# Linear attention between two graph layers: keys by values in two products a tile, the features' sum by VectorE, and work moved across the stages' borders

## The chip, the cores and the metric

One core of a Trainium2 chip runs the whole program in one launch. The metric is the device time of an execution in microseconds (us); the median of three executions stands for a kernel. TensorE (PE, with its weight loads PEld), VectorE (DVE), ScalarE (ACT) and GpSimd (POOL) compute, each in the order of its own instructions; SyncE (SP) and GpSimd issue transfers (DMA). Engines wait for each other by semaphores only.

## The reference, cut to what matters

```python
xn = layernorm(x)                                   # 1250 x 1024
x = x + gnn(xn, src, dst, ...) + mix(xn, w_qkv, w_out, b_out, proj)
x = x + ffn(layernorm(x))

def mix(x):                                         # 16 heads of 64, 256 features each
    q, k, v = split(x @ w_qkv)                      # 1250 x 64 a head
    feature = lambda y: exp(y @ proj - max(y @ proj, axis=-1))
    q_, k_ = feature(q), feature(k)                 # 1250 x 256
    kv = k_.T @ v                                   # 256 x 64
    k_sum = k_.sum(rows)                            # 256
    return (q_ @ kv) / (q_ @ k_sum + 1e-6) @ w_out + b_out
```

`gnn` is two graph layers (`sage0`, `sage1`): a mean over neighbours and a dense product each.

## The kernel before

The stages run one after the other: nodes, sage0, attention, sage1, tail. Each is a block with one instruction list per engine; a barrier of all engines closes it. To keep float32's precision, each operand is split into a high and a low float32r part, and a product is three: high by high, high by low, low by high (`exact_product`, L139).

The attention stage takes the heads in eight pairs (`HP`), and the 1250 rows in ten tiles of 125 (`NT`), two tiles to a step (`STEPS`). A pair has two halves. In the key half TensorE projects a key tile (`project`), VectorE takes the row maxima (`maximum`, L1455), ScalarE the exponentials (`features`, L1323) into one of two buffers `feat`; GpSimd splits even tiles into `k_hi` and all tiles into `k_lo` (`split_k`, L1269), ScalarE makes the odd `k_hi` (`odd_top`); TensorE multiplies them by the values into `ps_kv` (`add_kv`, L1585): six products a tile, values high by keys high, low by high, high by low, for two heads. The values have 66 columns (`VW`): 64 of the head, a column of ones that makes the features' sum `k_sum`, one blank. In the query half the query tiles go the same way as far as the features, which TensorE turns (`turn_q`, L1605); `turn_kv` (L1597) turns the finished `ps_kv` by four transposes, ScalarE and VectorE split it (`keep_kv`), and `multiply` (L1614) makes numerator and denominator of two query tiles.

The order is written out by hand in each engine's `pair` (TensorE L1652, ScalarE L1386, VectorE L1489, GpSimd's loop L1289, SP's L1214). Between the steps TensorE makes the query weights' product of this pair and the key product of the next (`gemm`, `some`), so it has always something to do. `multiply` of the last two steps of a pair lies in the next pair's key half, so there GpSimd finishes three outputs as well (`split_att`: product, high copy, low part, into a single buffer that SP stores; the high copy waits for the last store to land). In the last pair `fill` (L1635) begins sage1's first product into the same two PSUM banks.

SP issues the loads and stores of the stage in one order: the next pair's weights, projections and values, then the stores of the last three steps, the next key weights, the first two steps' stores. GpSimd, last of all, issues the first two slabs of the adjacency for sage1 (L1314, by `spread_dma`, two transfers each); the other three are issued in sage1.

At the start of the stage TensorE multiplies the three column tiles of the first key weights (`gemm("k", 0, ...)`, 72 products, L1701), with weights that sage0 has split already (`next_hi`, `next_lo`); `keep` copies the result out of PSUM.

Of the kernel before, what the change touches and what calls it, by code (L numbers as in the profile page):

```python
# [6 lines left out]
F32 = mybir.dt.float32  # L7
# [725 lines left out]
def stage_sage0(nc, space, before, w_neigh, w_self, bias, ffn_w1T, ffn_w2T, xT_hi, xT_lo, adj, adj_dram, wide, inv_col,  # L733
                ident, ones_r, unit_w, hT_hi_dram, hT_lo_dram, w1T_dram, w2T_dram, w_next):
# [4 lines left out]
    with ExitStack() as stack:  # L739
# [21 lines left out]
        ps_p = [m.bank(f"ps_p{i}") for i in range(2)]  # L761
# [29 lines left out]
        next_hi_ready = m.sem("next_hi_ready")  # L791
        f_in = m.sem("f_in")
# [124 lines left out]
        def _(dve):  # L917
# [54 lines left out]
            for f in range(NF_PAN):  # L972
# [26 lines left out]
                if f == NF_PAN - 1:  # L999
                    dve.wait_ge(next_hi_ready, 1)  # L1000
                    nc.vector.tensor_tensor(next_lo, next_raw, next_hi.bitcast(F32), ALU.subtract)
# [18 lines left out]
        def _(pe):  # L1020
# [30 lines left out]
            for f in range(NF_PAN):  # L1051
# [46 lines left out]
def stage_attention(nc, space, before, w_qkv, proj, xT_hi, xT_lo, ident, v_dram, oT_hi_dram, oT_lo_dram,  # L1098
                    hT_hi_dram, hT_lo_dram, next_raw, w_next, wn_hi, wn_lo, p_parts, v_out, h_out, k_first, adj,
                    adj_dram):  # L1100
# [5 lines left out]
    with ExitStack() as stack:  # L1106
# [12 lines left out]
        kvT = space.sb("kvT", [VW, 2 * NF], F32)  # L1119
# [5 lines left out]
        v_hi = space.sb("v_hi", [P, NT, 2, VW], F32R)  # L1125
        v_lo = space.sb("v_lo", [P, NT, 2, VW], F32R)
# [6 lines left out]
        ps_g = [m.psum(f"ps_g{i}", [P, BANK]) for i in range(2)]  # L1133
# [26 lines left out]
        k_ready = m.sem("k_ready")  # L1160
        kv_added = m.sem("kv_added")
# [27 lines left out]
        def _(sp):  # L1189
# [47 lines left out]
            for s in (2, 3, 4):  # L1237
                store(HP - 1, s)
            for c in range(CT):
                sp.wait_ge(h_in[c], 32)  # L1240

        @block.gpsimd
        def _(pool):
# [17 lines left out]
            def split_v(hp):  # L1261
                pool.wait_ge(raw_in["v"], hp * 16 + 16)
                pool.wait_ge(kv_added, hp * NT + 2)
                nc.gpsimd.tensor_copy(v_hi[0:M, :, :, 0:HD], raw_v[0:M, :, :, :]).then_inc(v_hi_ready, 1)  # L1264
                pool.wait_ge(v_hi_ready, hp + 1)
                nc.gpsimd.tensor_tensor(v_lo[0:M, :, :, 0:HD], raw_v[0:M, :, :, :], v_hi[0:M, :, :, 0:HD].bitcast(F32),
# [18 lines left out]
            pool.wait_ge(blank, 2)  # L1285
# [25 lines left out]
            pool.wait_ge(z_done, HP * 2 * NT)  # L1311
            pool.wait_ge(g_done["q"], HP * CT)
            for i in range(ADJ_EARLY):
                spread_dma(pool, adj[:, i, :, :].bitcast(F32), adj_dram[:, :, 2 * i * M:2 * (i + 1) * M], adj_in[i])  # L1314

        @block.scalar
        def _(act):
# [5 lines left out]
            def features(hp, t, i):  # L1323

                act.wait_ge(max_ready, hp * (2 * NT) + (i + 1))
                if i < NT:
                    act.wait_ge(k_ready, hp * NT + (t + 1))
                    if t < 2:
                        act.wait_ge(q_turned, hp * NT + (t + 1))
                else:  # L1330
                    act.wait_ge(q_turned, hp * NT + (t + 1))
                    if t < 2:
                        act.wait_ge(k_ready, hp * NT + (NT + 2))
# [1290 lines left out]
```

## Time and profile before

| What | Value |
|---|---|
| three executions | 1481.17, 1478.74, 1475.42 us; median 1478.74 |
| the profiled execution | 1474.94 us, its span 1473.1 us, mean granted clock 0.989 |
| TensorE busy | 1409.8 us, 96% of the span |
| VectorE, ScalarE, GpSimd busy | 753.0 (51%), 605.8 (41%), 311.5 (21%) us |
| features, L1335 | 320 instructions, 479 ns each |
| maxima, L1457 | 160, 683 ns each |
| `k_lo`, L1278 | 80, 1373 ns each |

Sage0 ends and attention begins at about 481 us of the span, sage1 begins at about 973 us. The page's slices show TensorE at nine tenths or more nearly everywhere; its granted clock is at full but for the slices around 973 us.

In the rows below a timeline row has its start (us), its length (us), engine, line, operation, output<-inputs, shapes and how many instructions were merged; in brackets the idle time of the engine before it and what ended that. POOLq and SPq are the issues of transfers. A row of windows has the stretch, its length, and for PE, PEld, DVE, ACT and POOL the busy us with the number of instructions, then the granted clock as a share of full speed, the DMA engines' busy share and GB/s. Recorded lengths of neighbouring instructions on one engine overlap, so the time one takes in a stream is the distance of starts.

### The profile page before, as it was taken

How to read it: one execution, taken by the hardware profiler on the slowest of the kernel's cores; microseconds unless marked ns; L12 is line 12 of the kernel's file. 1: busy time of each engine (PE TensorE's matmuls, PEld its weight loads, DVE VectorE, ACT ScalarE, POOL GpSimd, SP SyncE). 2: the span in 40 equal slices, each digit the busy share in tenths (PEclk: the TensorE clock that was granted, in tenths of full speed). 3: DMA queues.
4: the chain of work that ended last, by engine and by line, in shares of the span. 5: the costliest groups of instructions: out<-in, count | busy, mean ns of one | idle time of the engine just before them, and what ended most of it. 6: DMA issues, size and time to landing. Idle time of an engine off the chain costs nothing. (4 is left out here: it accounts for less than half of the span.)

```text
span 1473.1 us, 25239 instructions
## 1 busy us (share of the span) xinstructions
PE 1409.8 (96%) x9776; PEld 1338.7 (91%) x9778; DVE 753.0 (51%) x1523; ACT 605.8 (41%) x1334; POOL 311.5 (21%) x349
## 2 busy tenths in 40 slices
PE   6999999999999899999999999859999999999996
PEld 5899999999999899999999999859999999977774
DVE  7687562131413366766766766612231223267787
ACT  3388421121322466766766766511111212214444
POOL 2011000000000337448358356220000000000012
PEclk9999999999999999999999999979999999999999
DMA  9241632232413502212212203666031222473313
GB/s 241 46 100 34 214 108 77 78 107 73 141 56 103 147 8 82 64 33 82 61 36 82 61 18 125 216 174 175 22 97 32 85 70 60 131 224 99 84 57 112
DMA packets 138930, 140.39 MB, mean 95 GB/s; under 512 B 41177, under 2 KB 126083, under 8 KB 138446
## 3 DMA queue, kind: packets, MB, share of 16 engines
q1 hardware_dynamic: 133707, 119.93, 27.7%
q0 software_dynamic: 5120, 19.06, 4.5%
q8 instruction: 68, 1.11, 0.3%
q14 instruction: 35, 0.29, 0.1%
HBM read 94.77 MB, written 44.19 MB: 94 GB/s over the span
## 5 line engine op out<-in xcount | busy, mean ns | idle before, releaser
L1335 ACT ACTIVATE att_feat<-att_ps_z,att_neg_max 125x256 f32<-125x256 f32 x320 | 132.9, 479 | 98.5 <-DVE att_neg_max L1457 52.3
L1457 DVE TENSOR_REDUCE att_neg_max<-att_ps_z 125x2 f32<-125x512 f32 x160 | 103.3, 683 | 55.1 <-PE att_ps_z L1582 54.1
L1278 POOL TENSOR_TENSOR att_k_lo<-att_feat,att_k_hi 125x512 fp32r<-125x512 f32 x80 | 108.4, 1373 | 5.2 <-ACT att_k_hi L1344 2.0
L1933 PE MATMUL sage_ps_a<-late_p,late_adj 125*125 125x256 f32 x400 | 96.5, 281 | 0.0
L1935 PE MATMUL sage_ps_a<-late_p,late_adj 125*125 125x256 f32 x400 | 96.4, 281 | 0.0
L1847 ACT ACTIVATE sage_mean<-sage_ps_a,all_inv_col 125x256 f32<-125x256 f32 x40 | 19.0, 476 | 183.0 <-PE sage_ps_a L1935 183.0
L144 PE MATMUL sage_ps_p<-late_wn_hi,turned_hi 128*125 128x256 f32 x272 | 77.4, 285 | 15.5 <-DVEq L1907 15.5
L144 PE MATMUL sage_ps_s<-late_ws_hi,turned_hi 128*125 128x256 f32 x320 | 90.0, 281 | 1.8 <-DVE sage_mid L1894 1.4
L144 PE MATMUL sage_ps_p<-graph_wide_hi,turned_hi 128*125 128x256 f32 x320 | 89.8, 281 | 0.7 <-PEq L157 0.7
L145 PE MATMUL sage_ps_p<-graph_wide_lo,turned_hi 128*125 128x256 f32 x320 | 89.8, 281 | 0.0
L145 PE MATMUL sage_ps_s<-late_ws_lo,turned_hi 128*125 128x256 f32 x320 | 89.8, 281 | 0.0
L146 PE MATMUL sage_ps_s<-late_ws_hi,turned_lo 128*125 128x256 f32 x320 | 89.7, 280 | 0.0
L146 PE MATMUL sage_ps_p<-graph_wide_hi,turned_lo 128*125 128x256 f32 x320 | 89.7, 280 | 0.0
L1079 PE MATMUL sage_ps_n<-graph_adj,sage_p_lo 125*128 125x418 f32 (+1 forms) x240 | 84.5, 352 | 0.0
L1077 PE MATMUL sage_ps_n<-graph_adj,sage_p_hi 125*128 125x418 f32 (+1 forms) x240 | 84.5, 352 | 0.0
L1264 POOL CAST att_v_hi<-att_raw_v 125x1280 fp32r<-125x1280 f32 x8 | 10.1, 1262 | 344.7 <-DMA att_raw_v<-v 338.9
L1889 DVE TENSOR_TENSOR sage_mean<-sage_mean,sage_x_in 125x256 f32<-125x256 f32 x40 | 17.1, 426 | 128.3 <-ACT sage_mean L1847 128.2
L145 PE MATMUL sage_ps_p<-late_wn_lo,turned_hi 128*125 128x256 f32 x272 | 76.9, 283 | 0.0
L146 PE MATMUL sage_ps_p<-late_wn_hi,turned_lo 128*125 128x256 f32 x272 | 76.9, 283 | 0.0
L1933 PEld LDWEIGHTS sage_ps_a<-late_p,late_adj 125*125 125x125 f32 x400 | 74.3, 186 | 0.0
L1935 PEld LDWEIGHTS sage_ps_a<-late_p,late_adj 125*125 125x125 f32 x400 | 74.3, 186 | 0.0
L1479 DVE TENSOR_TENSOR att_qf_lo<-att_ps_t,att_qf_hi 128x500 fp32r<-128x500 f32 x80 | 51.2, 674 | 37.9 <-ACT att_qf_hi L1369 37.9
(334 smaller groups left out, 4500.8 us busy)
## 6 DMA issues: line engine op xcount, KB each, us to landing
sage_raw_f<-in_L_ffn_w SPq DMA_DIRECT2D x16, 512.0 KB, 4.1
adj_dram<-graph_adj SPq DMA_DIRECT2D x1, 5468.8 KB
late_adj<-adj_dram POOLq DMA_DIRECT2D x5, 1093.8 KB, 9.1
att_raw_v<-v SPq DMA_DIRECT2D x8, 625.0 KB
oT_hi<-att_att_hi SPq DMA_DIRECT2D x40, 125.0 KB, 1.7
oT_lo<-att_att_lo SPq DMA_DIRECT2D x40, 125.0 KB, 1.9
sage_x_in<-in_x SPq DMA_DIRECT2D x40, 125.0 KB
mid<-sage_mid SPq DMA_DIRECT2D x40, 125.0 KB
```

The lines of the kernel that those rows point to most:

```text
L144: pe.matmul(out, lh, rh, start=first, stop=False)
L145: pe.matmul(out, lh, rl, start=False, stop=False)
L146: last = pe.matmul(out, ll, rh, start=False, stop=final)
L1077: pe.matmul(ps_n[t][:, 0:WIDTH[t]], p_hi[0:M, a, at], adj[0:M, a, cols(t)], start=(a == 0), stop=False)
L1079: last = pe.matmul(ps_n[t][:, 0:WIDTH[t]], p_lo[0:M, a, at], adj[0:M, a, cols(t)], start=False, stop=(a == NT - 1))
L1278: nc.gpsimd.tensor_tensor(k_lo[0:M, t % 2, :], feat[0:M, t % 2, :], k_hi[0:M, t % 2, :].bitcast(F32), ALU.subtract).then_inc(k_ready, 1)
L1335: last = nc.scalar.activation(feat[0:M, t % 2, h * NF:(h + 1) * NF], ps_z[t % 2][0:M, h * NF:(h + 1) * NF], ACT.Exp, bias=neg_max[0:M, t % ...
L1457: nc.vector.tensor_reduce(neg_max[0:M, t % 2, :], ps_z[t % 2][0:M, :].rearrange("p (h f) -> p h f", h=2), AX_X, ALU.max, negate=True).then ...
L1479: nc.vector.tensor_tensor(qf_lo[:, n % 2, :, half(t)], ps_t[t % 2][:, 0:4 * M].rearrange("p (c n) -> p c n", n=M), qf_hi[:, n % 2, :, half ...
L1847: nc.scalar.activation(mean[0:M, t % 2, :], ps_a[t % 2][0:M, 0:PW], ACT.Copy, scale=inv_col[0:M, t:t + 1]).then_inc(mean_ready, 1)
L1933: pe.matmul(ps_a[t % 2][0:M, 0:PW], adj[0:M, t // 2, a, of(t)], p_hi[a], start=(a == 0), stop=False)
L1935: last = pe.matmul(ps_a[t % 2][0:M, 0:PW], adj[0:M, t // 2, a, of(t)], p_lo[a], start=False, stop=(a == NT - 1))
```

## The change

- `add_kv`: values high and low stand side by side in one tile `v` (128 columns), so one product per head gives both by `k_hi`, and a second gives values high by `k_lo`: four products instead of six.
- The column of ones is gone. VectorE adds the key features tile by tile (`add_k`, ten a pair) in PSUM (`ps_t[0]`), the last one into `k_sum`. It adds nine in the key half and the tenth between the first two maxima of the query half. `features` waits for the add that read its buffer.
- `turn_kv`: four products of the 128-row `kvT` with `pick` (two unit matrices, one above the other, so high and low rows are summed) and four products of `k_sum` with a column of ones, in float32, take the place of four transposes. `pick` is written once at the start of attention, after the stores of sage0 (`h_out`).
- The first key tile's product moves to the end of sage0; two PSUM banks are kept over all later stages.
- At the start, ScalarE and VectorE take `keep` between the splits. VectorE's split of `wk` moves: the first from ahead of pair 0 into it, the others from behind step 3's `keep` to ahead of its maxima.
- SP loads sage1's first weights (`next_raw`) in pair 2 instead of at the start, and issues the first two adjacency slabs behind its last stores, in GpSimd's place.
- `fill`'s first tile comes after `multiply(0)` in the last pair, and its fourth tile around `multiply(3)`.

```diff
# sage0, TensorE's end
+            pe.wait_ge(next_ready, 1)
+            for k in range(KC):
+                out = ps_p[1][:, 0:WIDTH[0]]
+                pe.matmul(out, next_hi[:, k, :], xT_hi[:, k, cols(0)], start=(k == 0), stop=False)
+                pe.matmul(out, next_hi[:, k, :], xT_lo[:, k, cols(0)], start=False, stop=False)
+                pe.matmul(out, next_lo[:, k, :], xT_hi[:, k, cols(0)], start=False, stop=(k == KC - 1))
# attention, SP
-            sp.dma_start(next_raw[:, :, :], panel(w_next, 0, PW)).then_inc(next_in, 16)
             for hp in range(HP):
+                if hp == 2:
+                    sp.dma_start(next_raw[:, :, :], panel(w_next, 0, PW)).then_inc(next_in, 16)
...
             for s in (2, 3, 4):
                 store(HP - 1, s)
+            sp.wait_ge(z_done, HP * 2 * NT)
+            for i in range(ADJ_EARLY):
+                spread_dma(sp, adj[:, i, :, :].bitcast(F32), adj_dram[:, :, 2 * i * M:2 * (i + 1) * M], adj_in[i])
# GpSimd, its end
-            pool.wait_ge(z_done, HP * 2 * NT)
-            pool.wait_ge(g_done["q"], HP * CT)
-            for i in range(ADJ_EARLY):
-                spread_dma(pool, ...)
# ScalarE, features
                     if t < 2:
                         act.wait_ge(q_turned, hp * NT + (t + 1))
+                    else:
+                        act.wait_ge(k_summed, hp * NT + (t - 1))
# VectorE
+            def add_k(hp, t):
+                dve.wait_ge(feat_ready, hp * (2 * NT) + (t + 3))
...
+                to = k_sum if t == NT - 1 else ps_t[0]
+                if t == 0:
+                    nc.vector.tensor_copy(to[0:M, :], feat[0:M, 0, :]).then_inc(k_summed, 1)
+                else:
+                    nc.vector.tensor_tensor(to[0:M, :], ps_t[0][0:M, :], feat[0:M, t % 2, :], ALU.add).then_inc(k_summed, 1)
...
                 for s in range(STEPS):
+                    if s == 3 and not last:
+                        split_w("k", hp + 1)
                     maximum(hp, 2 * s, 2 * s)
                     maximum(hp, 2 * s + 1, 2 * s + 1)
                     if hp and s < 3:
                         invert(hp - 1, 2 + s)
+                    add_k(hp, 2 * s)
                     if s in KEEP:
                         keep("q", hp, KEEP[s])
-                    if s == 3 and hp and not last:
-                        split_w("k", hp + 1)
+                    if s < STEPS - 1:
+                        add_k(hp, 2 * s + 1)
                 for s in range(STEPS):
                     maximum(hp, 2 * s, NT + 2 * s)
+                    if s == 0:
+                        add_k(hp, NT - 1)
# TensorE, add_kv and turn_kv
+                for h in range(2):
+                    at = slice(h * NF, (h + 1) * NF)
+                    pe.matmul(ps_kv[:, at], v[0:M, t, h, :], k_hi[0:M, t % 2, at], ...)
+                pe.wait_ge(k_ready, hp * NT + (t + 3))
+                for h in range(2):
+                    at = slice(h * NF, (h + 1) * NF)
+                    last = pe.matmul(ps_kv[0:HD, at], v[0:M, t, h, 0:HD], k_lo[0:M, t % 2, at], ...)
...
                 for f in range(4):
-                    last = pe.transpose(ps_o[:, f * VW:(f + 1) * VW], kvT[:, f * P:(f + 1) * P], ident[0:VW, 0:VW])
+                    part = slice(f * P, (f + 1) * P)
+                    pe.matmul(ps_o[:, f * VW:f * VW + HD], kvT[:, part], pick[:, 0:HD], start=True, stop=True)
+                    last = pe.matmul(ps_o[:, f * VW + HD:(f + 1) * VW], k_sum[0:M, part], pick[0:M, HD:VW], ...)
```

## Rows read from the trace of the kernel before

**Rows 1.** Windows over the two halves of pair 1: start:end length, busy us per engine.
```profile
553.20:581.00 27.80, 27.68 (x191) 26.89 (x190) 16.81 (x22) 18.17 (x42) 23.16 (x26) 1.00 0.38 108
581.00:609.00 28.00, 28.00 (x200) 27.71 (x200) 21.31 (x33) 19.89 (x51) 8.79 (x10) 1.00 0.03 11
```

**Rows 2.** Timeline of TensorE, its three waits: start us, length, [idle before <- releaser].
```profile
482.19 0.46 PE L1567 MATMUL att_ps_g<-turned_hi,graph_wide_hi 128*128 128x418 f32 x1 [4.18 <-PEq L1700]
...
927.67 0.38 PE L1646 MATMUL att_ps_g<-late_wn_hi,turned_hi 128*125 128x256 f32 x1 [2.19 <-DVE late_wn_lo L1526]
...
973.84 0.58 PE L144 MATMUL sage_ps_p<-late_wn_hi,turned_hi 128*125 128x256 f32 x1 [15.47 <-DVEq L1907]
```

**Rows 3.** Timeline of TensorE, pair 1, from the last products of the key half.
```profile
578.16 0.39 PE L1592 MATMUL att_ps_kv<-att_k_hi,att_v_hi 125*66 125x256 f32 x2
...
584.09 0.28 PE L1581 MATMUL att_ps_z<-att_pj_hi,att_qT 128*125 128x256 f32 x1
...
587.62 0.41 PE L1602 MATMUL att_ps_o<-all_ident,att_kvT 66*128 66x66 f32 x4
587.84 0.44 PE L1567 MATMUL att_ps_g<-turned_hi,att_wk_hi 128*128 128x418 f32 x1
```

**Rows 4.** Timeline of TensorE, the one plain float32 product of sage0.
```profile
308.93 0.38 PE L1066 MATMUL sage_ps_p<-sage_total,all_ones_r 128*128 128x2 f32 x2 [0.42 <-DVE sage_total L944]
309.17 0.43 PE L1077 MATMUL sage_ps_n<-graph_adj,sage_p_hi 125*128 125x418 f32 x1
```

**Rows 5.** Timeline of GpSimd, key half of pair 1.
```profile
556.36 0.62 POOL L1274 CAST att_k_hi<-att_feat 125x512 fp32r<-125x512 f32 x1 [1.66 <-ACT att_feat L1335]
...
567.63 0.40 POOL L1256 CAST att_att_hi<-att_att 128x250 fp32r<-128x250 f32 x1 [2.22 <-DMA oT_lo<-att_att_lo]
...
574.63 3.62 POOL L1278 TENSOR_TENSOR att_k_lo<-att_feat,att_k_hi 125x512 fp32r<-125x512 f32 x2
...
578.89 2.55 POOL L1278 TENSOR_TENSOR att_k_lo<-att_feat,att_k_hi 125x512 fp32r<-125x512 f32 x2
```

**Rows 6.** Waits, 525 to 905 us: total us, times, longest.
```profile
POOL att_att_hi L1256 <- DMA oT_lo<-att_att_lo: 13.7, 6, 2.6
```

**Rows 7.** Timeline of VectorE, pair 1.
```profile
574.62 1.23 DVE L1446 TENSOR_TENSOR att_wk_lo<-att_raw_k,att_wk_hi 128x1024 fp32r<-128x1024 f32 x1
...
581.51 1.29 DVE L1457 TENSOR_REDUCE att_neg_max<-att_ps_z 125x2 f32<-125x512 f32 x2
```

**Rows 8.** Timeline of SP, TensorE and GpSimd where attention begins.
```profile
481.39 0.39 SPq L1191 DMA_DIRECT2D att_raw_q<-in_L_mix_w_qkv  x1
...
488.42 0.36 PE L1567 MATMUL att_ps_g<-turned_hi,graph_wide_hi 128*128 128x418 f32 x1
...
492.99 0.35 PE L1567 MATMUL att_ps_g<-turned_hi,graph_wide_hi 128*128 128x414 f32 x1
...
494.42 1.26 POOL L1264 CAST att_v_hi<-att_raw_v 125x1280 fp32r<-125x1280 f32 x1 [338.92 <-DMA att_raw_v<-v]
...
502.41 0.62 POOL L1274 CAST att_k_hi<-att_feat 125x512 fp32r<-125x512 f32 x1 [2.94 <-ACT att_feat L1335]
```

**Rows 9.** Timeline of GpSimd, SP, VectorE and TensorE where sage1 begins.
```profile
959.83 0.60 POOL L121 DMA_DIRECT2D late_adj<-adj_dram  x1
...
973.46 0.38 SPq L1763 DMA_DIRECT2D late_raw_s<-in_L_gnn_W_self  x1
...
983.67 3.75 DVE L1869 TENSOR_TENSOR late_ws_lo<-late_raw_s,late_ws_hi 128x2048 fp32r<-128x2048 f32 x1 [1.38 <-ACT late_ws_hi L1832]
...
987.47 0.39 PE L144 MATMUL sage_ps_s<-late_ws_hi,turned_hi 128*125 128x256 f32 x1 [0.40 <-DVE late_ws_lo L1869]
```

**Rows 10.** Windows inside the gap: granted clock, DMA share, GB/s stand last.
```profile
961.00:962.00 1.00, 0.00 (x0) 0.00 (x0) 0.00 (x0) 0.00 (x0) 0.00 (x0) 0.50 1.08 300
...
971.00:972.00 1.00, 0.00 (x0) 0.00 (x0) 0.00 (x0) 0.00 (x0) 0.00 (x0) 0.50 0.11 25
```

**Rows 11.** DMA issues, 480 to 500 us: KB each, us to landing.
```profile
later_next_raw<-in_L_gnn_W_neigh SPq DMA_DIRECT2D x1, 1024.0 KB, 9.7
```

More of the change, by code:

```diff
@@ L760, in stage_sage0 @@
         scale = space.sb("scale", [P, 2], F32)
-        ps_p = [m.bank(f"ps_p{i}") for i in range(2)]
+        ps_p = kept_banks
         ps_s = [m.bank(f"ps_s{t}") for t in range(CT)]
@@ L1118, in stage_attention @@
         qf_lo = space.sb("qf_lo", [P, 2, 4, PAIR], F32R)
[L1119 removed]
+        kvT = space.sb("kvT", [P, 2 * NF], F32)
         kv_hi = space.sb("kv_hi", [P, 4, P], F32R)
@@ L1132, in stage_attention @@
         att = space.sb("att", [P, PAIR], F32)
-        ps_g = [m.psum(f"ps_g{i}", [P, BANK]) for i in range(2)]
+        pick = space.sb("pick", [P, VW], F32)
+        k_sum = space.sb("k_sum", [P, 2 * NF], F32)
+        ps_g = kept_banks
         ps_z = [m.psum(f"ps_z{i}", [P, BANK]) for i in range(2)]
@@ L1351, in keep_kvT @@
                 act.wait_ge(kv_added, hp * NT + (NT + 2))
-                nc.scalar.copy(kvT[:, :], ps_kv[0:VW, :]).then_inc(kvT_ready, 1)
+                nc.scalar.copy(kvT[:, :], ps_kv[:, :]).then_inc(kvT_ready, 1)
             def keep_kv(hp):
@@ L1424, in keep_p @@
                 nc.scalar.copy(p_parts[t][0], ps_g[t % 2][0:M, 0:PW]).then_inc(p_hi_ready, 1)
+            keep("k", 0, 0)
             act.wait_ge(raw_in["q"], 16)
             nc.scalar.copy(w_hi["q"][:, :, :], raw["q"][:, :, :]).then_inc(w_hi_ready["q"], 1)
+            keep("k", 0, 1)
             split_p(0)
-            for t in range(CT):
-                keep("k", 0, t)
+            keep("k", 0, 2)
             for hp in range(HP):
@@ L1532, in keep_p @@
                                         ALU.subtract).then_inc(p_ready, 1)
-            nc.vector.memset(v_hi[:, :, :, HD:HD + 1].bitcast(F32), 1.0)
-            nc.vector.memset(v_hi[:, :, :, HD + 1:VW].bitcast(F32), 0.0).then_inc(blank, 1)
-            nc.vector.memset(v_lo[:, :, :, HD:VW].bitcast(F32), 0.0).then_inc(blank, 1)
             dve.sem_inc(w_hi_ready["k"], 1)
+            keep("k", 0, 0)
             split_w("q", 0)
+            keep("k", 0, 1)
             split_p(0)
-            for t in range(CT):
-                keep("k", 0, t)
-            split_w("k", 1)
+            keep("k", 0, 2)
+            for c in range(CT):
+                dve.wait_ge(h_out[c], 32 * KC)
+            for r in HALVES:
+                nc.vector.tensor_copy(pick[r, 0:HD], ident[r, r]).then_inc(blank, 1)
+            nc.vector.memset(pick[:, HD:VW], 1.0).then_inc(blank, 1)
             for hp in range(HP):
@@ L1598, in turn_kv @@
                 pe.wait_ge(kvT_ready, hp + 1)
+                pe.wait_ge(k_summed, (hp + 1) * NT)
                 if hp:
                     pe.wait_ge(o_kept, hp * STEPS)
+                else:
+                    pe.wait_ge(blank, 3)
                 for f in range(4):
-                    last = pe.transpose(ps_o[:, f * VW:(f + 1) * VW], kvT[:, f * P:(f + 1) * P], ident[0:VW, 0:VW])
+                    part = slice(f * P, (f + 1) * P)
+                    pe.matmul(ps_o[:, f * VW:f * VW + HD], kvT[:, part], pick[:, 0:HD], start=True, stop=True)
+                    last = pe.matmul(ps_o[:, f * VW + HD:(f + 1) * VW], k_sum[0:M, part], pick[0:M, HD:VW], start=True,
+                                     stop=True)
                 last.then_inc(kv_turned, 1)
@@ L1693, in pair @@
                     elif s >= STEPS - EARLY:
+                        if s == STEPS - EARLY:
+                            fill(0, 0, KC // 2)
                         fill(s - (STEPS - EARLY), KC // 2, KC)
@@ L1705, in _ @@
             turn_q(HP - 1, NT - 1)
+            fill(EARLY, 0, KC // 2)
             multiply(HP - 1, 3)
+            fill(EARLY, KC // 2, KC)
             multiply(HP - 1, 4)
-            for t in range(EARLY, FILL):
+            for t in range(EARLY + 1, FILL):
                 fill(t, 0, KC)
@@ L1725, in stage_sage1 @@
         x_in = space.sb("x_in", [P, 2, PW], F32)
-        ps_p = [m.bank(f"ps_p{i}") for i in range(2)]
+        ps_p = kept_banks
         ps_a = [m.bank(f"ps_a{i}") for i in range(2)]
@@ L1985, in stage_tail @@
         spare = rest.sb("spare", [P, 2], F32)
-        ps_x = [m.bank(f"ps_x{i}") for i in range(2)]
+        ps_x = kept_banks
         ps_h = [m.bank(f"ps_h{i}") for i in range(2)]
```

60 lines of the change are left out of this document (33 added, 27 removed).

## The prediction

> **What bounds the kernel now.** The busy shares of the page come first: TensorE is busy nearly all the time and every other engine about half of it or less, so a change pays where it shortens TensorE's stream or one of its few waits. The windows over one middle pair of heads (pair 1) show the same inside the attention stage: 27.68 of 27.80 us and all of 28.00 us [rows 1]. GpSimd, at 23.16 of 27.80 us in the first, key half, is the next one there. The timeline of TensorE then gives the waits worth having: 4.18 us where attention begins, 2.19 us in its last pair, 15.47 us where sage1 begins [rows 2].
>
> **The end of attention: -12.4 us.** The 15.47 us end with a barrier. GpSimd's last instruction, the issue of an adjacency load, ends at 960.43; SP issues the first load of sage1 only at 973.46 [rows 9]. In between only DMA moves, until about 971.8 (share 0.11 in the window from 971) [rows 10]. I read this as GpSimd not leaving the stage before the transfers it issued have landed. SP does leave its stage with stores under way: its last store of sage0 is followed by an attention load within a microsecond, at 481.39 [rows 8]. After the change SP issues the two adjacency slabs behind its last store, and GpSimd's four issues go; with its queue filling up I give SP 2 to 3 us for them. The reordered `fill` puts `multiply(0)`, 12 products of 0.12, into the 2.19 us wait, which moves what follows some 1.4 us forward; the pieces of `fill` put around `multiply(3)` and `(4)` cost nothing, since the stores of these, not TensorE, end the stage. So sage1 can begin near 960 instead of 973.84. It can't use all of that: `ws_lo`, which its self products need, was ready at 987.42 (983.67 + 3.75) [rows 9]. Its 1 MB load now stands behind 2.2 MB on SP's queue; at the 300 GB/s of the gap's best window [rows 10] both land near 969, and then come the ScalarE copy and the 3.75 us subtraction, so 975 instead of 987.47 [rows 9]. Gain 12.4; bounds 9 (SP stuck in its queue for 5 us more) and 15 (the slabs at the rate of other loads). The wait that replaces the old one is on `ws_lo`, some 1 to 2 us. In the gap the granted clock was 0.50, that is 1.2 GHz [rows 10]; whether a wait of some 4 us still lowers it I count as nothing either way.
>
> **The start: -3.4 us.** The first key tile's 24 products move to the end of sage0, where TensorE idles 4.18 us. At full clock a tile takes 4.57 (488.42 to 492.99); the first one, after the idle, took 6.23 (482.19 to 488.42) [rows 2, 8]. TensorE now is last in sage0: its wait began at 482.19 - 4.18 = 478.0, and 4.57 more is 482.6, so the barrier and SP's first loads (481.39) [rows 8] come about 1.5 later, and the second tile starts 4.7 earlier. But `add_kv(0)` meets GpSimd: the values landed at 494.42, now 1.5 later; splitting them and `wk` takes 502.41 - 2.94 - 494.42 = 5.05 [rows 8]; then `k_hi(0)` and `k_lo(0)`, 1.9 together by their rows [rows 5], are done at 502.9. TensorE came there near 505 (492.99 + 4.57, 24 products of 0.19, 16 of 0.12, 1 us of waits) and was through some 0.7 later; now it is through at 503. I carry 3.1 us past this place, add 1.9 for the lighter products of pair 0, and take off 1.2 for `turn_kv` (below) and 0.4 for a late maximum: 3.4. Bounds 1 and 6. The new order of `keep` and the splits, the three small writes of `pick`, the dropped memsets and the wait on `h_out` cost nothing: they lie beside the two tiles that TensorE still has to multiply, and the stores behind `h_out` are issued before 481.39, ten microseconds before VectorE asks for them.
>
> **The products of the key half.** Each `add_kv` loses 2 of 6 products; two in 0.39 with 0.28 for one is a pitch of 0.11 to 0.12 [rows 3], so 0.236 per call, 2.36 per pair, 18.9 in all. How much of that lies on the path? In pair 1 GpSimd works from `k_hi(0)` at 556.36 to the end of `k_lo(9)` at 581.44 and stands still once, 2.22 us for a store's landing [rows 5]; in six pairs this wait is 13.7 us [rows 6]. Nothing in the change shortens that chain. TensorE reached the low products of `add_kv(7)` at 578.16 + 4 x 0.12 = 578.63, and `k_lo(7)` was ready at 574.63 + 3.62 = 578.25 [rows 3, 5]: 0.38 us of slack. With 8 x 0.236 = 1.9 saved up to there it arrives at 576.7 and waits 1.5. `add_kv(8)` and `(9)` then save 0.47. Behind them the maxima of the query half begin at 581.51 [rows 7], set by ScalarE's features(9), which wait for `k_lo(7)`, not by TensorE. The last `add_k` stands between the two maxima: 581.51 + 3 x 0.65 and the features' two overlapping activations (0.48 each, in the table) make 584.3, while the fourth projection, once at 584.56 (584.09 + 4 x 0.12) [rows 3], would be due at 583.7. So 0.3 of 2.36 is left, in pairs 1 to 6.
>
> **The adds.** No row shows this add; a maximum over the same 125x512 from PSUM is 0.65 [rows 7], a subtraction of 1024 columns 1.23 [rows 7], so 0.6 to 1.2 each. I take 0.65, the row of its size: 6.5 per pair, on a VectorE at 16.81 of 27.80 in the key half [rows 1]. Hidden behind TensorE then, except the 0.65 above. `kvT`'s copy takes 128 rows for 66; were it slower, some 2 us pass before `turn_kv` asks for it. Each add waits for features; behind it in VectorE's queue stand the next maxima, for which the next features and projections wait. In the tightest steps (0 and 1, with a reciprocal each) the maxima come some 0.6 late by my count, and the features still precede TensorE by over 1 us. The split of `wk`, moved two maxima forward, slows GpSimd wherever it falls: the pair of `k_lo` beside it took 3.62 instead of 2.55 [rows 5, 7]. That stays 1.07.
>
> **`turn_kv`: +1.2 per pair.** Four transposes, 0.22 to 0.3 (587.62 to 587.84 and a slow successor) [rows 3], become four products with `pick` and four with one column, both in plain float32. Such a call shows as two instructions, 0.12 apart although they had two columns [rows 4]. So 16 instructions, between 16 x 0.06 (the transposes' pitch) = 1.0 and 16 x 0.12 = 1.9. I take 8 x 0.06 + 8 x 0.12 = 1.45, less 0.25. TensorE has no gap in the query half [rows 1], so it all counts. The Trainium skill ("FP8 and Floating Point Precision", TensorE Precision Notes) says that true FP32 takes four passes through the array; read as columns only, the four `pick` products would stream 4 x 256 columns, an estimate of 0.47, and the net price would be 0.2 per pair and my sum some 6 us lower. The row of two columns speaks for a price per instruction instead.
>
> So pairs 1 to 6 cost -0.3 + 1.2 = +0.9 each, **+5.4 us** (bounds +2 and +9). Pair 7 has no next pair's products to load or to fill with, and its GpSimd waited for TensorE, so its 1.9 counts, less the late maximum and part of `turn_kv`: **-0.6 us** (-2 to +1).
>
> **`next_raw` moved: +3 us.** SP issues this 1 MB load ahead of pair 2's `q`, `p` and `v` loads. The store for which GpSimd stands still queues behind them all, so the 2.22 us wait grows by the transfer once: 9.7 us when it shared the queue [rows 11], about 3 at the 300 GB/s above; GpSimd's chain binds, so it counts. Bounds 0 and 5. At its old place nothing waited for it.
>
> Sum: -12.4 - 3.4 + 5.4 - 0.6 + 3.0 = -8.0. The profiled execution took 1474.94 (span 1473.1), so 1466.9; the median of the three runs is 3.8 higher, 1478.74, so the median I predict is **1470.7**. The renamed PSUM banks change no instruction.
>
> **Rivals.** *The saving of the products arrives in full* (22%): GpSimd's chain yields, say because its 2.22 us wait vanishes. Then pairs 1 to 6 are -2.36 + 1.2 = -1.2 instead of +0.9, 12.3 us less: 1458.4. For it: TensorE was never seen waiting long for GpSimd. Against: the chain has no other gap. *VectorE becomes the bound of the key half* (10%): an add that takes 1.2, with the one before it and the features to wait for, makes steps 0 and 1 2.2 us later than I count, and 9 x 0.55 = 5 over the half, of which some 2 are slack; 3 us per pair in seven pairs, +21: 1492, slower. It decides from about 1.0 us per add. Against: the 0.65 of the row. *The gap before sage1 stays* (8%): if the barrier waits for the landing whoever issues, 12.4 us are missing: 1483. For it: release and landing lie 1.7 us apart; against: SP at 481.39. My forecast has 52%, its own range 1463 to 1478; 8% go to mixtures of these.
>
> The range that holds 8 of 10 goes from 1457 (full saving) to 1480. About 0.5%, 7.4 us, is what a measurement can tell from no change. Below 1471.3: a little over half of the forecast, the full saving, 0.53. Above 1486.1: VectorE and mixtures, 0.15. Between: 0.32.
>
> **What would show it.** Right: TensorE's wait before sage1 at 3 to 6 us and one of 1 to 2 us on `ws_lo`; in pairs 1 to 6 waits of TensorE for `k_lo` near `add_kv(4)` to `(7)`, about 1.5 us a pair, and a pair period near 56.8 instead of 55.9; adds at 0.6 to 0.7; `turn_kv` about 1.5; a GpSimd wait of 5 us in pair 2. Wrong: a pair period of 54.7 (the chain does not bind), adds above 1.0, or a barrier that still follows the adjacency's landing.

## The result, and the profile after

| kernel | median, us | ratio to before, 95% interval |
|---|---|---|
| before | 1477.76 (4 runs) | |
| changed | 1485.62 (1484.29 to 1487.15, 4 runs) | 1.0048 [1.0035, 1.0061] |

The changed kernel is slower by 7.9 us, where 8.0 faster was forecast; it lies above the range's upper end of 1480. The profiled execution took 1484.29 (span 1482.5), 9.4 more than the one of before. On the page of the changed kernel TensorE's busy time grew by 3.2 us, VectorE's by 51.

```profile
span 1482.5 us, 25286 instructions
...
PE 1413.0 (95%) x9714; PEld 1339.3 (90%) x9714; DVE 804.3 (54%) x1603; ACT 607.7 (41%) x1334; POOL 309.7 (21%) x345
```

TensorE's timeline (columns as in [rows 2]): the first `add_kv`, a late projection of pair 1, `turn_kv` of pair 3, and the waits where sage1 begins.

```profile
501.95 0.47 PE L1621 MATMUL att_ps_kv<-att_k_hi,att_v 125*128 125x256 f32 x2 [1.14 <-POOL att_k_hi L1288]
...
581.29 0.38 PE L1613 MATMUL att_ps_z<-att_pj_hi,att_qT 128*125 128x256 f32 x1 [0.46 <-ACT att_feat L1347]
...
643.76 0.33 PE L1640 MATMUL att_ps_o<-att_pick,att_kvT 128*128 128x64 f32 x2
...
700.54 0.33 PE L1640 MATMUL att_ps_o<-att_pick,att_kvT 128*128 128x64 f32 x2
...
700.91 0.41 PE L1640 MATMUL att_ps_o<-att_pick,att_kvT 128*128 128x64 f32 x2
701.16 0.34 PE L1641 MATMUL att_ps_o<-att_pick,att_k_sum 125*128 125x2 f32 x2
701.35 0.41 PE L1640 MATMUL att_ps_o<-att_pick,att_kvT 128*128 128x64 f32 x2
...
758.18 0.33 PE L1640 MATMUL att_ps_o<-att_pick,att_kvT 128*128 128x64 f32 x2
...
970.67 0.58 PE L144 MATMUL kept<-late_wn_hi,turned_hi 128*125 128x256 f32 x1 [7.60 <-DVEq L1954]
987.81 0.38 PE L144 MATMUL sage_ps_s<-late_ws_hi,turned_hi 128*125 128x256 f32 x1 [2.99 <-DVE late_ws_lo L1916]
...
1025.27 0.58 PE L144 MATMUL sage_ps_s<-late_ws_hi,turned_hi 128*125 128x256 f32 x1 [5.97 <-DVE sage_mid L1941]
```

The big wait is halved, from 15.47 [rows 2] to 7.60, and two new ones stand behind it: 2.99 on `ws_lo`, where [rows 9] have 0.40, and 5.97 on a sage1 output, where the kernel before waited 1.36:

```profile
1020.33 0.38 PE L144 MATMUL sage_ps_s<-late_ws_hi,turned_hi 128*125 128x256 f32 x1 [1.36 <-DVE sage_mid L1894]
```

So sage1's first product starts 3.17 earlier than in [rows 2], but its first self product 0.34 later than in [rows 9].

GpSimd's timeline: the first key tile, then the waits for a store's landing in pairs 1, 2 and 3.

```profile
501.19 0.62 POOL L1288 CAST att_k_hi<-att_feat 125x512 fp32r<-125x512 f32 x1
...
564.61 0.39 POOL L1270 CAST att_att_hi<-att_att 128x250 fp32r<-128x250 f32 x1 [1.92 <-DMA oT_lo<-att_att_lo]
...
624.35 0.42 POOL L1270 CAST att_att_hi<-att_att 128x250 fp32r<-128x250 f32 x1 [4.73 <-DMA oT_lo<-att_att_lo]
...
680.72 0.40 POOL L1270 CAST att_att_hi<-att_att 128x250 fp32r<-128x250 f32 x1 [1.79 <-DMA oT_lo<-att_att_lo]
```

A pair's period is the distance of two `turn_kv`. Of the lines above, pair 3 takes 700.54 - 643.76 = 56.78 and waits 1.79, pair 4 57.64 and 2.62. Over pairs 1 to 6 the waits are 1.92, 4.73, 1.79, 2.62, 3.21 and 1.67, the periods 56.95, 59.33, 56.78, 57.64, 58.26 and 56.69: the period is 55.0 plus GpSimd's wait (54.6 in pair 2). Before, it was 55.9, 56.1 once, with waits of 2.0 to 2.7; pair 2 of the kernel before, from 587.62 [rows 3] to this line, takes 55.89:

```profile
643.51 0.41 PE L1602 MATMUL att_ps_o<-all_ident,att_kvT 66*128 66x66 f32 x4
```

SP's timeline where attention ends; then VectorE's: three adds of pair 1, `ws_lo`, and the input tile that sage1's output waits for.

```profile
964.08 0.43 SPq L1211 DMA_DIRECT2D oT_lo<-att_att_lo  x1
964.56 0.65 SPq L120 DMA_DIRECT2D late_adj<-adj_dram  x1
...
966.98 2.46 SPq L121 DMA_DIRECT2D late_adj<-adj_dram  x1
970.28 0.41 SPq L1810 DMA_DIRECT2D late_raw_s<-in_L_gnn_W_self  x1
```

```profile
564.99 1.48 DVE L1484 TENSOR_TENSOR att_ps_t<-att_ps_t,att_feat 125x512 f32<-125x512 f32 x2
...
579.07 0.69 DVE L1484 TENSOR_TENSOR att_k_sum<-att_ps_t,att_feat 125x512 f32<-125x512 f32 x1
...
985.47 2.29 DVE L1916 TENSOR_TENSOR late_ws_lo<-late_raw_s,late_ws_hi 128x2048 fp32r<-128x2048 f32 x1 [5.43 <-ACT late_ws_hi L1879]
...
1023.87 0.43 DVE L1932 TENSOR_TENSOR sage_x_in<-sage_x_in,sage_bias 125x256 f32<-125x256 f32 x1 [13.50 <-DMA sage_x_in<-in_x]
```

The slabs hold SP for 4.9 us (964.56 to 969.44), and `raw_s`, issued behind them, takes 13.2 us to land against 5.2 before. Windows around sage1's second long wait (clock, DMA share and GB/s last): it leaves TensorE at half clock, 1.2 GHz, until about 1031. Before, the clock was 1.00 there.

```profile
1022.00:1024.00 2.00, 0.00 (x0) 0.00 (x0) 0.13 (x1) 0.00 (x0) 0.00 (x0) 1.00 0.34 120
1024.00:1026.00 2.00, 0.73 (x3) 0.73 (x4) 1.93 (x4) 0.00 (x0) 0.00 (x0) 0.55 0.16 57
1026.00:1028.00 2.00, 2.00 (x12) 2.00 (x11) 1.97 (x3) 0.00 (x0) 0.00 (x0) 0.50 0.33 97
```

The ledger of the two profiled executions, on TensorE: the first `turn_kv` comes 4.3 earlier (531.77 to 527.48); seven periods are 10.4 longer; the stretch from the last `turn_kv` to the last product of attention is 1.4 shorter (the wait of 2.19 [rows 2] in it is 0.52 now). So the last product of attention ends 4.7 later (958.37 to 963.07), and from there to the end another 4.7 are lost. That last figure is -7.9 (the wait), +0.9 (half clock lasts longer after the restart), +2.6 (`ws_lo`), +4.6 (the output), +2.6 (half clock behind it), +1.9 (nearly all of it a load of the tail, waited for 1.97 instead of 0.15).

### The profile page after: what moved, and what is told of

Same layout as the page of the kernel before. It is cut to its first block and busy times, and to the rows that moved or that the text cites. A ratio compares the mean times of both kernels' runs of the same rounds, so it can differ in the third digit from the quotient of the medians.

```text
span 1482.5 us, 25286 instructions
## 1 busy us (share of the span) xinstructions
PE 1413.0 (95%) x9714; PEld 1339.3 (90%) x9714; DVE 804.3 (54%) x1603; ACT 607.7 (41%) x1334; POOL 309.7 (21%) x345
## 5 line engine op out<-in xcount | busy, mean ns | idle before, releaser
L1470 DVE TENSOR_REDUCE att_neg_max<-att_ps_z 125x2 f32<-125x512 f32 x160 | 104.7, 684 | 12.7 <-PE att_ps_z L1614 11.8
L144 PE MATMUL kept<-graph_wide_hi,turned_hi 128*125 128x256 f32 x320 | 89.8, 281 | 0.7 <-PEq L157 0.7
L145 PE MATMUL kept<-graph_wide_lo,turned_hi 128*125 128x256 f32 x320 | 89.8, 281 | 0.0
L146 PE MATMUL kept<-graph_wide_hi,turned_lo 128*125 128x256 f32 x320 | 89.7, 280 | 0.0
L144 PE MATMUL kept<-late_wn_hi,turned_hi 128*125 128x256 f32 x272 | 77.8, 286 | 7.6 <-DVEq L1954 7.6
L1278 POOL CAST att_v<-att_raw_v 125x1280 fp32r<-125x1280 f32 x8 | 10.1, 1258 | 341.3 <-DMA att_raw_v<-v 340.4
L145 PE MATMUL kept<-late_wn_lo,turned_hi 128*125 128x256 f32 x272 | 77.4, 285 | 0.0
L146 PE MATMUL kept<-late_wn_hi,turned_lo 128*125 128x256 f32 x272 | 77.4, 284 | 0.0
```

Of the source, the lines that this page charges most:

```text
L144: pe.matmul(out, lh, rh, start=first, stop=False)
L145: pe.matmul(out, lh, rl, start=False, stop=False)
L146: last = pe.matmul(out, ll, rh, start=False, stop=final)
L1470: nc.vector.tensor_reduce(neg_max[0:M, t % 2, :], ps_z[t % 2][0:M, :].rearrange("p (h f) -> p h f", h=2), AX_X, ALU.max, negate=True).then ...
```

## The experiments

Times are medians in us; the ratio is to the kernel before, which was measured again beside each group of runs (1477.0 to 1478.6). "The changed kernel" is the 1485.62 above.

**The adjacency slabs.** Back on GpSimd in the changed kernel:

```diff
-            sp.wait_ge(z_done, HP * 2 * NT)
-            for i in range(ADJ_EARLY): spread_dma(sp, adj[...], ...)
+            pool.wait_ge(z_done, ...); pool.wait_ge(g_done["q"], ...)   # behind GpSimd's last split_att
+            for i in range(ADJ_EARLY): spread_dma(pool, adj[...], ...)
```

> The changed kernel, with the two adjacency slabs issued by GpSimd after its last split again. Theory (the slabs on SP's queue give back what they save: the sage1 weights stand behind 2.2 MB, and the traffic that used to run in the 15.5 us gap runs into sage1's first tiles): the wait before sage1 grows from 7.6 back to about 15.5, but the wait for ws_lo (2.99) and the one for sage_mid (5.97, with the half clock after it 2.2) shrink to 0.4 and 1.4, so the kernel is about 4.7 us faster than the changed one, near 1481. Rival (the move is a gain as forecast, and something else costs): slower than the changed kernel by the 7.9 us that the wait grows, near 1493.

1485.96, ratio 1.0051 [1.0033, 1.0069]: neither. Within the intervals the changed kernel gains and loses nothing by the move. In the profiled execution the waits move as the theory said: 17.18 before sage1, since GpSimd's last split now ends after TensorE (slabs issued from 968.70), none on `ws_lo`, 1.56 on the output. But it also has 10 us at half clock in the last pair, where the changed kernel had 3, so it can't size the sum. The same move alone in the kernel before:

> The kernel before, with only the adjacency's issues moved to SP. Theory: wait before sage1 near 7.6, then waits on ws_lo near 3 and on sage_mid near 6 and half clock: 4 to 5 us slower than before, near 1482. Rival (the forecast of the prediction): 12.4 us faster, near 1465. Half of it, 7.9 us, if only the shorter barrier counts.

1475.36, 0.9982 [0.9969, 0.9995]: a gain of 2.7 us (0.7 to 4.6 by the interval), not the loss of the theory, and far from the rival's 12.4. TensorE's and SP's timelines:

```profile
965.14 0.58 PE L144 MATMUL sage_ps_p<-late_wn_hi,turned_hi 128*125 128x256 f32 x1 [6.10 <-DVEq L1906]
...
981.16 0.38 PE L144 MATMUL sage_ps_s<-late_ws_hi,turned_hi 128*125 128x256 f32 x1 [3.08 <-DVE late_ws_lo L1868]
```

```profile
961.46 2.42 SPq L121 DMA_DIRECT2D late_adj<-adj_dram  x1
964.75 0.41 SPq L1762 DMA_DIRECT2D late_raw_s<-in_L_gnn_W_self  x1
```

The barrier no longer follows the landing: 9.4 us are gained there (15.47 to 6.10), and 2.7 are paid back at `ws_lo`, 3.4 at the output (4.72 for 1.36), and more in the half clock behind both. So I put the same slabs behind the first two stores of the last pair, in the changed kernel:

```diff
                 for s in (0, 1):
                     store(hp, s)
+                    if hp == HP - 1:
+                        sp.wait_ge(z_done, HP * 2 * NT)
+                        spread_dma(sp, adj[:, s, :, :], ..., adj_in[s])
```

> The changed kernel, with SP's two adjacency slabs issued behind the first two stores of the last pair, some 13 us sooner than behind the last store. Theory (the slabs in front of the sage1 weights give the gain back): the wait before sage1 falls from 7.6 to 2 to 3, the one for ws_lo from 3.0 to 0, the one for sage_mid from 6 to 1 or 2, with less half clock behind it: 10 to 14 us faster than the changed kernel, near 1473. Rival (sage1's start is bound by all the traffic that it needs, wherever the slabs stand): the waits move, under 4 us.

1474.46, 0.9977 [0.9967, 0.9986]: 11 us faster than the changed kernel. SP's and TensorE's timelines:

```profile
950.11 0.66 SPq L120 DMA_DIRECT2D late_adj<-adj_dram  x1
...
956.84 0.85 SPq L121 DMA_DIRECT2D late_adj<-adj_dram  x1
...
971.70 0.43 SPq L1211 DMA_DIRECT2D oT_lo<-att_att_lo  x1
972.76 0.40 SPq L1810 DMA_DIRECT2D late_raw_s<-in_L_gnn_W_self  x1
```

```profile
973.14 0.58 PE L144 MATMUL kept<-late_wn_hi,turned_hi 128*125 128x256 f32 x1 [5.84 <-DVEq L1954]
...
1019.02 0.39 PE L144 MATMUL sage_ps_s<-late_ws_hi,turned_hi 128*125 128x256 f32 x1 [1.52 <-DVE sage_mid L1941]
```

`raw_s` lands in 5.1 us again, the wait for `ws_lo` is gone, the output's is 1.52. The theory holds for what it is about, the place of the slabs in the queue: from TensorE's last product of attention to the end the profile has 508.2 us, against 519.4 in the changed kernel and 514.8 before. Only the first wait stayed larger than expected (5.84 for 2 to 3). The last stores now stand behind the slabs: GpSimd waits 4.98 for a landing, where the changed kernel had 1.91, and SP issues its last store at 971.70 only.

```profile
966.58 0.39 POOL L1270 CAST att_att_hi<-att_att 128x250 fp32r<-128x250 f32 x1 [4.98 <-DMA oT_lo<-att_att_lo]
```

**What sets the key half.** In the first run SP issues one store ahead of the projection and value loads:

```diff
                     load_w("q", hp + 1)
+                if hp:
+                    store(hp - 1, 2)
...
-                    for s in (2, 3, 4):
+                    for s in (3, 4):
```

> The changed kernel, where SP issues the store of step 2 ahead of the projection and value loads instead of behind them. In the changed kernel the period of pairs 1 to 6 is 55.0 us plus GpSimd's wait for that store's landing (1.92, 4.73, 1.79, 2.62, 3.21, 1.67). Theory (GpSimd's chain binds the key half): the waits go, pairs 1 and 3 to 6 take about 55.0 each, 11 us less in all, and pair 2 loses part of its 4.7: 11 to 15 us faster than the changed kernel, 1471 to 1475. Rival (VectorE, with its adds, binds the key half): the periods stay at 56.7 and more, under 3 us.

1485.44, 1.0052 [1.0034, 1.0069], no gain: the edit didn't take the wait away. GpSimd now waits for the next store, behind the loads that moved (1.84, 2.97, 1.95, 1.81, 2.47, 2.26), and the periods are 55.4 plus that wait. The same order in the kernel before:

> The kernel before with the same order of SP's queue. Theory: GpSimd's wait (2.0 to 2.7 a pair) goes, but TensorE's stream of 55.9 us binds there, so no difference, within 2 us. Rival (the wait cost something before too): up to 13.7 us faster.

1481.74, 1.0021 [1.0009, 1.0033]: 3 us slower, a miss. Periods go from 55.9 to between 56.1 and 56.7: one step later in the half GpSimd seems to have too little slack for a wait of this size, even there. In the next run the loads stand behind all three stores:

```diff
-                if hp == 2: sp.dma_start(next_raw, ...)
                     load_w("q", hp + 1)
-                    load_p(hp + 1); load_v(hp + 1)        # with their waits
                 if hp:
                     for s in (2, 3, 4): store(hp - 1, s)
+                    load_v(hp + 1); load_p(hp + 1)
                 ... load_w("k", hp + 2)
+                if hp == 2: sp.dma_start(next_raw, ...)
```

> The changed kernel, where SP issues the value, projection and next_raw loads behind all three stores of a key half. In the run before this one the store that moved up landed early, but GpSimd then waited for the next store behind the loads, 1.8 to 3.0 a pair, and the period was 55.4 plus that wait. Theory (GpSimd's chain, its wait for landings included, sets the period of pairs 1 to 6): the waits go, the periods fall to 55.0 to 55.4 (TensorE's own stream is 55.0), 13 to 16 us faster than the changed kernel, near 1471. Rival (VectorE's adds bind): periods stay above 56.5, under 4 us.

1475.17, 0.9984 [0.9972, 0.9996], 10 us faster than the changed kernel, less than the theory's 13 to 16. GpSimd waits 0.2 us for stores in six pairs, and the periods are a flat 56.3 (56.26 to 56.38): above TensorE's 55.0, below the 56.5 set for the rival. A second limit shows. So I left the adds out, and with them the features' waits for them, first with the changed kernel's order of SP and then with the loads last:

```diff
             def add_k(hp, t):
+                if t:
+                    return
...
-                to = k_sum if t == NT - 1 else ps_t[0]
...
+                nc.vector.tensor_copy(k_sum[0:M, :], feat[0:M, 0, :]).then_inc(k_summed, 1)
```

> The changed kernel without nine of the ten adds of a pair (k_sum gets the first tile's features only, so the denominators are left out of the computation). Theory (VectorE is not the bound of the key half): only the late maximum of the query half (0.46 a pair) and a little of the key half go, 2 to 5 us faster, and the periods still follow GpSimd's wait one to one. Rival (VectorE binds): 10 us or more, and the periods fall to 55.0 though GpSimd's waits stay.

1478.82, 1.0000 [0.9987, 1.0012]: 6.8 us faster than the changed kernel, more than the theory said and less than the rival. Pair 2 takes 53.5 plus its wait of 5.2, pair 5 53.5 plus 3.2. So in pair 5, with the same wait of 3.2, the adds cost 1.5 us (58.26 for 56.72): 0.7 of it is the late maximum (below), the rest lies ahead of it, where TensorE waits for GpSimd. The four pairs with waits of 1.7 to 2.2 take 55.95, not one to one with the wait; TensorE still waits for `k_lo` in them (0.19 at 574.66).

> The changed kernel with value, projection and next_raw loads behind the stores, without nine of the ten adds (denominators left out). Theory (with no landing to wait for, the adds in VectorE's queue set the 56.3): the periods fall to TensorE's 55.0 to 55.3, 6 to 9 us faster than the run with the adds (1475.2). Rival (GpSimd's or ScalarE's own work sets it): periods of 56 and more, under 3 us.

1464.68, 0.9913 [0.9899, 0.9927]: 10.5 us faster than with the adds, and every period is 55.0. The rival falls. Of the 11.8 us between the two profiled executions 6.8 lie ahead of the end of attention (8.2 in the seven periods, with a start 1.3 later); 5.0 lie behind it, 3.5 of them in sage1's wait for its output (6.45 against 2.91), for which the adds give no reason. Where the 1.3 us of a period went shows in pair 3 with the adds, on TensorE and on VectorE, and on VectorE without them:

```profile
693.40 0.38 PE L1614 MATMUL att_ps_z<-att_pj_hi,att_qT 128*125 128x256 f32 x1 [0.56 <-ACT att_feat L1348]
```

```profile
690.47 0.69 DVE L1471 TENSOR_REDUCE att_neg_max<-att_ps_z 125x2 f32<-125x512 f32 x1
691.19 0.69 DVE L1485 TENSOR_TENSOR att_k_sum<-att_ps_t,att_feat 125x512 f32<-125x512 f32 x1
691.80 0.68 DVE L1471 TENSOR_REDUCE att_neg_max<-att_ps_z 125x2 f32<-125x512 f32 x1
```

```profile
691.20 1.29 DVE L1470 TENSOR_REDUCE att_neg_max<-att_ps_z 125x2 f32<-125x512 f32 x2 [1.59 <-PE att_ps_z L1610]
```

The tenth add stands between the first two maxima of the query half. So the second maximum comes late, with it the features, and with these TensorE's fourth projection, which writes where the features read. With the starts of TensorE's instructions in the two runs side by side, 0.84 us of the 1.26 are lost at this projection, in every pair; without the adds it doesn't wait. The other 0.4 are lost in the key half, where two projections come late behind features. Windows of the key half of pair 1 (busy us of PE, PEld, DVE, ACT, POOL), with the adds and without:

```profile
553.40:578.00 24.60, 24.52 (x163) 23.77 (x163) 22.07 (x30) 16.07 (x38) 22.01 (x24) 1.00 0.25 71
```

```profile
553.40:578.00 24.60, 24.50 (x165) 24.14 (x164) 17.16 (x23) 16.82 (x39) 21.91 (x25) 1.00 0.27 77
```

GpSimd is as busy in both, VectorE at 22.07 of 24.60 with the adds. Whether the 0.4 are VectorE's own work or the features' waits for the adds isn't shown, since the run drops both; a run that moves the tenth add alone is missing. The order of the adds matters as well:

```diff
                     maximum(hp, 2 * s, 2 * s)
+                    if s: add_k(hp, 2 * s - 2)
...
                     maximum(hp, 2 * s + 1, 2 * s + 1)
+                    if s: add_k(hp, 2 * s - 1)
...
-                    add_k(hp, 2 * s)                       # and 2 * s + 1; kept in the last step only
```

> The run with both SP edits, and each add a step later, behind the first maximum of the next step, so that VectorE doesn't wait for features with maxima queued behind it. There GpSimd no longer waits, but the period stays at a flat 56.3 against TensorE's 55.0. Theory (the floor is VectorE's queue: maxima behind adds that wait for features): the periods fall to 55.0 to 55.5 and the kernel to 1460 to 1463. Rival (the floor is GpSimd's or ScalarE's work itself): periods of 56.0 or more, within 2 us of 1467.4.

1473.76, 0.9978 [0.9966, 0.9989]: 6.4 slower than the run it starts from (1467.39, below), with periods of 57.0, outside theory and rival. TensorE's projections of the query half in pair 3:

```profile
697.21 0.38 PE L1617 MATMUL att_ps_z<-att_pj_hi,att_qT 128*125 128x256 f32 x1 [0.80 <-ACT att_feat L1348]
...
698.40 0.38 PE L1617 MATMUL att_ps_z<-att_pj_hi,att_qT 128*125 128x256 f32 x1 [0.46 <-ACT att_feat L1348]
```

Now two projections wait instead of one: the first maximum of the query half (695.60) stands behind the ninth add (694.99), the second (696.80) behind the tenth (696.20). My remedy put one more add where an add costs.

**The parts as a whole.** Both SP edits together, the loads last and the slabs early:

> The two edits together. If they act in different places, their gains add: 24 to 28 us faster than the changed kernel, 1458 to 1462. If sage1's start has its own bound, it is no faster than the one with the loads last alone.

1467.39, 0.9927 [0.9912, 0.9941]: 18.2 faster than the changed kernel, 10.4 faster than before, less than the sum of the two by 3.

Then I undid the products' part (six products with the column of ones, no adds, four transposes) and kept all moves, and then the same with the slabs early:

```diff
-                for h in range(2): pe.matmul(ps_kv[:, at], v[...], k_hi[...]) ...
+                for n, (l, r) in enumerate(((v_hi, k_hi), (v_lo, k_hi), (v_hi, k_lo))): ...
...
-                    pe.matmul(ps_o[...], kvT[:, part], pick[:, 0:HD], ...)
+                    last = pe.transpose(ps_o[...], kvT[...], ident[0:VW, 0:VW])
```

> The changed kernel with the products' part alone undone: six products a tile with the column of ones, no adds, four transposes; all that was moved stays moved. Theory (that part is a loss: 1.5 us a pair for turn_kv and 2.6 of new waits against 2.36 saved): the periods fall from 57.6 on the mean to 55.9, TensorE's stream, except pair 2 with the next_raw load: 7 to 10 us faster than the changed kernel, 1476 to 1479. Rival (the part is worth its 2.36 a pair and the moves cost the time): 10 us or more slower than the changed kernel.

1473.08, 0.9968 [0.9956, 0.9980]: 12.5 faster than the changed kernel, more than the theory's 7 to 10. The periods are 55.9, in pair 2 57.0; over pairs 1 to 6 that is 9.2 less than in the changed kernel. The part that names the change costs the time.

> The same, with the adjacency slabs issued behind the first two stores of the last pair, as in the run where that gave 11 us. Theory: both gains add, 1465 to 1468, the same as or below the run with both SP edits and the new products (1467.4). Rival (the new products are worth it once the loads are last): 1471 or more.

1463.98, 0.9912 [0.9898, 0.9926], 1 below the theory's 1465 to 1468. The next run has `next_raw` behind pair 2's stores too:

> The run with the old products and the early slabs, with sage1's weights (next_raw) loaded behind the stores of pair 2's key half instead of ahead of the loads. Theory (GpSimd's wait for a landing, 5.7 in pair 2, sets that pair alone): pair 2 falls from 59.6 to 55.9, so 3 to 4 us faster, 1460 to 1461. Rival (the load only collides later): within 1 us of 1464.

1460.97, 0.9891 [0.9878, 0.9905], the fastest here: 17 us below before. GpSimd's waits for landings (total, times, longest), first with `next_raw` ahead of the loads, then behind the stores:

```profile
POOL att_att_hi L1267 <- DMA oT_lo<-att_att_lo: 17.7, 6, 5.7
```

```profile
POOL att_att_hi L1267 <- DMA oT_lo<-att_att_lo: 13.3, 6, 2.5
```

Pair 2 falls from 59.59 (with some 3 us at half clock in it) to 55.89, as expected.

**The start.** The first tile alone in the kernel before:

```diff
+            pe.wait_ge(next_ready, 1)
+            for k in range(KC): ...                        # sage0's end: 24 products into ps_p[1]
...
-            gemm("k", 0, 0, CT * KC, start_up=True)
+            gemm("k", 0, KC, (CT - 1) * KC, start_up=True)
```

> The kernel before with only the first key tile's product moved to the end of sage0. In the changed kernel the first turn_kv came 1.7 to 4.3 us sooner than before, 1.9 of which the lighter products of pair 0 can give. Theory (the move is worth what the prediction gave it without the products, about 3 us less GpSimd's binding): turn_kv of pair 0 2 to 3 us sooner and 1475 to 1476. Rival (the keys wait for GpSimd and the values anyway): within 1 us of before.

1479.72, 1.0018 [1.0007, 1.0028]: 2.7 slower, outside both. Its timelines of GpSimd, VectorE and TensorE:

```profile
501.08 1.04 POOL L1253 CAST att_wk_hi<-att_raw_k 128x1024 fp32r<-128x1024 f32 x1
```

```profile
502.15 1.23 DVE L1453 TENSOR_TENSOR att_wk_lo<-att_raw_k,att_wk_hi 128x1024 fp32r<-128x1024 f32 x1 [2.86 <-POOL att_wk_hi L1253]
503.41 1.29 DVE L1464 TENSOR_REDUCE att_neg_max<-att_ps_z 125x2 f32<-125x512 f32 x2
```

```profile
505.03 0.38 PE L1587 MATMUL att_ps_z<-att_pj_hi,att_kT 128*125 128x256 f32 x1 [3.68 <-ACT att_feat L1342]
```

VectorE's split of `wk` stands ahead of the first maxima and waits for GpSimd, which waits for the values: the earlier keys only wait longer. Besides, SP's first load of the stage comes at 484.25, 2.9 later than before [rows 8]. The other way round, the tile goes back into attention and VectorE's new order is kept:

> The run with the old products (1473.1), with the first key tile's product back in attention; VectorE's and ScalarE's new order at the start stays. Theory (the values' split on GpSimd sets the first add_kv, not the keys): the first turn_kv within 1 us of that run and the same time within 1.5 us. Rival (the moved tile gives the start its gain): 3 to 4 us slower.

1473.38, 0.9971 [0.9960, 0.9983], 0.3 from the run with the tile moved, as the theory said. Its reason doesn't hold, though. The first `add_kv` with the tile back in attention and with the tile moved:

```profile
504.87 0.40 PE L1592 MATMUL att_ps_kv<-att_k_hi,att_v_hi 125*66 125x256 f32 x2
```

```profile
501.51 0.42 PE L1599 MATMUL att_ps_kv<-att_k_hi,att_v_hi 125*66 125x256 f32 x2 [1.23 <-POOL att_k_hi L1285]
```

The tile does bring the first `add_kv` forward, by 3.4 us, but 1.0 of it is left at the first `turn_kv` (531.23 against 530.25), and the medians show nothing. VectorE's new order alone gives 0.5 (`add_kv` at 505.40 before). Only the two together gain at the start, and most of that is lost again within pair 0.

## Why the prediction was wrong

**The end of attention, -12.4: the step that failed.** From TensorE's last product of attention to the end the profile has +4.7; with the 1.4 gained ahead of it that is +3.2 for -12.4, so 15.6 of the 17.4 us between forecast and profile lie here. Alone, the move of the slabs is worth 2.7. Two sentences of this step broke. "So sage1 can begin near 960": the slabs held SP 4.9 us instead of 2 to 3, and began only behind stores that end 1.4 after TensorE. "Both land near 969", so `ws_lo` at 975: I put 300 GB/s on 3.2 MB in a row; `raw_s` was issued at 970.28, behind the slabs, with sage1's bias and input loads at its heels, and `ws_lo` was ready at 987.76. What I left out entirely: the traffic that had run in the gap now runs beside sage1's first tiles, and the wait for the input tile and a clock drop follow from it. The slabs issued some 13 us sooner, and nothing else changed, take 11 us off the changed kernel. That the barrier doesn't wait for SP's transfers was right (restart at 970.67, with a DMA share of 1.17 in the window from 970), so the rival that landed nearest, 1483, did so by luck: it had another mechanism.

**The start, -3.4: right in sum.** `k_hi(0)` came at 501.19 where 501.0 was forecast, `add_kv(0)` was through at 503.4 for 503. The first `turn_kv` came 4.3 earlier, where 3.1 + 1.9 - 0.4 = 4.6 was forecast; in the profiles of the other runs with this start and these products it is 1.7 to 4.1. The cause was misplaced in part: I credited the moved tile and counted the new order of `keep` and the splits as nothing. Without the new order the tile costs 2.7 us, and in the run with the old products, putting it back changes the time by 0.3 only.

**The key half: mechanism right.** The chain of GpSimd with its store wait binds, as said: TensorE waits for `k_lo`, the period follows the wait one to one, and the wait in pair 2 is 4.73 where 5 was forecast. In pair 1, beside the run whose periods are 55.0, TensorE loses 1.2 us at the low products (1.5 forecast) and 0.7 at the late maximum (0.6 forecast). Pairs 1 to 6 grew by 10.1 us (345.65 for 335.51), where 5.4 + 3.0 was forecast; `turn_kv` makes 1.5 of the 1.7 between them.

**`turn_kv`: 1.71 per pair, forecast 1.45.** In the rows a 64-column call takes 0.25 (700.91 to 701.16) and a two-column one 0.19, 16 instructions in all: inside the bounds, and 2 us more over eight pairs. The Trainium skill ("FP8 and Floating Point Precision", TensorE Precision Notes) says that true FP32 takes four passes. Read as columns that was an estimate of 0.47 for the four wide calls together; the trace, with 0.25 for each, doesn't agree with that reading.

**The adds: size right, part of their price missed.** The last add of pair 1 takes 0.69, a pair of them 1.48. I held them hidden behind TensorE except for the 0.65 at the late maximum. That part came as said: 0.7 to 0.8 a pair. What I missed is the key half: up to 0.8 a pair in the changed kernel, by way of GpSimd (pair 5), and still 0.4 once GpSimd's waits are gone. Without nine of the ten adds the changed kernel is 6.8 us faster, the one with the loads last 10.5, of which some 8 lie in the pairs. The rival was to decide only from 1.0 us per add; adds of 0.7 cost this already. The busy share in [rows 1], 16.81 of 27.80, doesn't tell of that: what costs is which maximum or which features stand behind an add.

The range's upper end, 1480, was too low by 5.6 us: the range joined no loss in the key half with no gain at the border, and each was open.

## What to carry to other kernels

A transfer that goes from an idle gap to a queue is paid where it lands: ask what stands behind it and which loads ran in the gap. When TensorE's stream is shortened, look for the next two limits, not one: here GpSimd's wait for a store's landing (periods of 57.6 on the mean) and, at 56.3, the adds on VectorE, two thirds of it a single add between two maxima; only with both gone did the 0.9 us per pair arrive. The order of SP's queue (loads behind the stores, slabs early) was worth 18 us to the changed kernel, while the new products, as built, brought a loss: no run that computes all of the attention with the new products came below the fastest with the old ones (1467.39 against 1460.97).

## What the runs showed of the hardware

Short waits of TensorE inside a dense stretch can cost more than their length. In the changed kernel, after 1.9 us of waits in pair 2 (626 to 628), the granted clock was 0.50, that is 1.2 GHz, until about 632; 1.5 us of waits in pair 5 (799 to 801) left it at 1.00. One profiled execution, the first of the experiments, kept it at 0.50 from 929 to 938 after waits of 2.3 us in the last pair; in the changed kernel the same waits were followed by 3 us at half clock. By an estimate from these lengths, half of each, profiled executions of neighbouring kernels differ by 3 to 4 us for this alone, so the medians of several runs decide between them.
